# Moving the last high/low split of pair 0's attention outputs ahead of the sort gates' chain

**Profiler page.** How to read it: one execution, slowest core, us unless ns; L and a number is a source line. 1 busy time by engine, 2 the same in 40 slices (tenths; PEclk the granted TensorE clock), 3 DMA queues, 4 the chain that set the end, 5 groups by cost and what they waited for, 6 DMA issues and landing times.

```text
span 483.1 us, 10977 instructions; the slowest of 8 cores (479.9 to 483.1 us)
## 1 busy us (share of the span) xinstructions
PE 468.1 (97%) x3589; PEld 399.6 (83%) x3589; DVE 331.0 (69%) x602; ACT 280.0 (58%) x506; POOL 113.9 (24%) x105
## 2 busy tenths in 40 slices
PE   8899899999999999999999999999999999999994
PEld 8787798988889898898878888888788888888873
DVE  3857778887879868795752425667676677766664
ACT  2657248656686575866776455555555555555542
POOL 4274205004040130301331222222222222222200
PEclk9899999999999999999999999999999999999999
DMA  8943201001010010030120111111111112110003
GB/s 206 303 127 115 79 1 45 2 2 47 2 45 1 2 45 1 3 89 2 26 63 23 31 58 43 45 44 55 55 45 44 45 51 60 44 43 23 1 1 87
DMA packets 12726, 24.28 MB, mean 50 GB/s; under 512 B 1152, under 2 KB 5376, under 8 KB 12544
## 3 DMA queue, kind: packets, MB, share of 16 engines
q1 hardware_dynamic: 12096, 22.42, 15.8%
q10 hardware_dynamic: 576, 1.17, 1.0%
HBM read 20.44 MB, written 1.05 MB: 44 GB/s over the span
## 4 chain that ended last, share of the span: by engine, by line
PE 84%; DVE 7%; issue 3%; ACT 2%; DMA 2%; DVEq 0%; POOL 0%; ACTq 0%; POOLq 0%
PE ps L599 23%; PE ps L601 22%; PE ps L600 22%; PE ps L684 5%; PE ps L762 4%; PE ps L714 3%; PE ps L739 2%; DMA xb<-in_x 2%; PE ps L747 2%; PE ps L729 1%; DVE stats L1043 1%; DVE pr L1133 1%; DVE rmax L1131 1%; PE ps L786 1%; DVE rsum L1142 1%
## 5 line engine op out<-in xcount | busy, mean ns | idle before, releaser
L1003 ACT ACTIVATE slots_l<-ps,consts 128x512 f32<-128x512 f32 x80 | 55.0, 689 | 94.3 <-PE ps L601 93.4
L584 POOL TENSOR_TENSOR mixed_l<-rows_x,mixed_h 128x512 fp32r<-128x512 f32 x40 | 51.8, 1298 | 171.9 <-ACT mixed_h L994 171.9
L1256 DVE TENSOR_TENSOR slots_l<-slots_l 128x512 f32<-128x512 f32 x64 | 44.3, 692 | 55.2 <-ACT slots_l L1003 55.2
L1262 DVE TENSOR_TENSOR wl<-slots_l,wh 128x512 fp32r<-128x512 f32 x80 | 54.9, 686 | 30.5 <-ACT wh L1014 30.5
L599 PE MATMUL ps<-wh,mixed_h 128*128 128x512 f32 x160 | 63.0, 394 | 2.1 <-DVE wl L1262 1.9
L599 PE MATMUL ps<-xh,mixed_h 128*128 128x512 f32 x160 | 62.7, 392 | 0.0
L601 PE MATMUL ps<-wh,mixed_l 128*128 128x512 f32 x160 | 62.6, 391 | 0.0
L600 PE MATMUL ps<-wl,mixed_h 128*128 128x512 f32 x160 | 62.6, 391 | 0.0
L601 PE MATMUL ps<-xh,mixed_l 128*128 128x512 f32 x160 | 62.5, 391 | 0.0
L600 PE MATMUL ps<-xl,mixed_h 128*128 128x512 f32 x160 | 62.3, 389 | 0.0
L579 POOL TENSOR_TENSOR pr<-pr,rinv 128x512 f32<-128x512 f32 x20 | 20.8, 1044 | 150.9 <-DVE rinv L1144 150.9
(11 more groups left out here) (151 smaller groups left out, 946.0 us busy)
## 6 DMA issues: line engine op xcount, KB each, us to landing
rows_x<-in_block_w SPq DMA_DIRECT2D x40, 256.0 KB, 2.6
wst<-in_pair_w SPq DMA_DIRECT2D x8, 512.0 KB, 6.0
rows_x<-slots_l SPq DMA_DIRECT2D x32, 64.0 KB
featw<-in_feat_w SPq DMA_DIRECT2D x1, 1536.0 KB, 18.9
slots_l<-in_x SPq DMA_DIRECT2D x2, 512.0 KB, 13.4
acc<-in_own SPq DMA_DIRECT2D x1, 1024.0 KB, 21.1
out<-acc SPq DMA_DIRECT2D x4, 256.0 KB, 3.0
consts<-in_consts ACTq DMA_DIRECT2D x1, 566.0 KB, 13.3
```

Source lines behind the costliest of these rows:

```text
L584: nc.gpsimd.tensor_tensor(ffn_l[:, k % SLOTS, :], stage[:, k % SLOTS, :], ffn_h[:, k % SLOTS, :].bitcast(F32), ALU.subtract).then_inc(bloc ...
L1003: nc.scalar.activation(hid[:, n % 2, :], psum("h", k, t), ACT.Silu, bias=bias[:, k:k + 1]).then_inc(*free_of(("h", k, t)))
L1256: nc.vector.tensor_tensor(src, src, cwb[:, r % 2, t * FT:(t + 1) * FT], ALU.mult).then_inc(hid_scaled, 1)
L1262: nc.vector.tensor_tensor(gw[:, n % 2, :], hid[:, n % 2, :], gh[:, n % 2, :].bitcast(F32), ALU.subtract).then_inc(g_ready, 1)
```

**Timings so far.**

| what | value |
|---|---|
| time, median of 3 runs | 486.4 us (485.24 to 486.87) |
| the profiled execution | 484.64 us, span of its slowest core 483.1 us |
| spans of the 8 cores | 479.9 to 483.1 us |
| TensorE busy | 468.1 us, 97% of the span |
| VectorE busy | 331.0 us, 69% |
| ScalarE busy | 280.0 us, 58% |
| GpSimd busy | 113.9 us, 24% |
| chain that ended last | TensorE 84%, VectorE 7%, issue 3%, ScalarE 2%, DMA 2% |

**Task.**

```python
q, k, v = heads(x @ w_q), heads(x @ w_k), heads(x @ w_v)         # 16 heads of 64
# heads 0-3 (pairs 0 and 1): attention within a window of three buckets
attn = softmax(einsum('bnie,bnje->bnij', blq, blk_windows))
local_out = einsum('bnij,bnje->bnie', attn, blv_windows)
# heads 4-15 (pairs 2 to 7): buckets of keys are mixed by sort gates
feats = concat([bq.sum(2), bk.sum(2)])                           # sums of each bucket
R = softmax(relu(einsum('bud,bdv->buv', feats, sort_w)))         # the gates
bk2 = concat([einsum('buv,bvtd->butd', R, bk), bk]); bv2 = ...   # mixed keys and values
sink_out = softmax(bq @ bk2 * dh**-0.5) @ bv2
out = concat([local_out, sink_out]) @ w_out + b_out
# mixture of experts: softmax router, top 8 of 64, two shared experts
return x + out + moe
```

**Patch.** Two neighbouring entries of the list change places: the step of the last quarter of pair 0's outputs, `("pv", 0, 3)`, now stands ahead of `("gate",)`. TensorE has no `gate` part, so its instructions keep their order; on VectorE and ScalarE the two parts change places. Nothing is added or taken away.

```diff
           ("feat",), ("op", 0, 1), ("pv", 0, 0), ("logits", 0), ("logit",), ("op", 0, 2),
-          ("gate",), ("pv", 0, 3), ("logits", 1), ("op", 0, 0),
+          ("pv", 0, 3), ("gate",), ("logits", 1), ("op", 0, 0),
           ("ldp", 3), ("turnl", 0), ("op", 0, 3), ("splitw", 2), ("v2", 1, 0), ("s", 1, 0), ("v2", 1, 1), ("s", 1, 1),
```

**After the run.** About level: a run takes 0.26% less time than it did.

With the change the kernel takes 484.73 us (median of 7 runs); before it takes 486.4 us. The ratio is 0.9974 with a 95% interval of 0.9964 to 0.9984, which is about 1.3 us less (0.8 to 1.8): a small gain, clear of the spread, and just inside the band of 0.3%. The ratio leaves out the slow runs (over 500 us: two of the seven before, one of the seven with the change), while the two medians, which lie 1.67 us apart, count them.

A forecast was written before the change was run, and what follows sets the result against it. The prediction took TensorE, busy 97% of the span, to bound the kernel. The wait of 1.21 us removed, less 0.3 us of longer waiting at the mix, gave 0.9 us and 485.5 us, range 484.4 to 486.7.

The forecast's parts named there:

- The term of 1.21 us for the wait that goes: TensorE's idle time ahead of pair 0's last op, until 59.69 us, was to vanish: 1.21 us gained.
- The low part is there at about 57.2 us, ahead of TensorE: Pair 0's last low part (aol) was to be ready at about 57.2 us, before TensorE reaches the last op at 58.48.
- VectorE gains only 0.35 us at the first row maximum of pair 1's softmax, and about 0.9 in all by its copies of pair 2's keys: VectorE was to gain 0.35 us at pair 1's first maximum and 0.53 more at its ScalarE wait, together about 0.9.
- TensorE waits 0.3 us longer at the mix: At about 77.4 us, TensorE's 0.2 us wait for VectorE's copy of pair 2's keys was to grow by 0.3 us.
- The net gain of 0.9 us: Over the whole kernel, 1.21 us gained less 0.3 lost ahead of the mix was to leave 0.9 us.
- The feared way to a slower time: Delayed gates make VectorE limit pair 1's softmax and the mixing, costing TensorE over 1.2 us: 487.9 us; slower by over 0.3%: 0.06.

**Why the prediction was nearly right, and which terms were mis-sized.**

The main cause of the measured gain: in the kernel before, VectorE took the low part of pair 0's last attention outputs only behind the gates' chain, and TensorE stood idle for it 1.21 us ahead of the last output product. With the subtraction ahead of the chain that wait is gone on all eight cores, TensorE is 1.44 us further at pair 1's first transposes (mean of the eight cores, counted from the products of the sort features, which stand ahead of all that the change touches), and after a give-back of 0.6 us at the mix, the products of the gates with pair 2's keys and values some 18 us later, it keeps 0.82 us to the last stage. The kernel went from 486.4 to 484.73 us; the ratio 0.9974 (0.9964 to 0.9984) makes it about 1.3 us.

- **The term of 1.21 us for the wait that goes: right in kind, too small.** The wait did go, and it was VectorE's place in its queue that made it: with ScalarE's copy alone moved ahead of the exponential, the wait stayed 1.2 us and the ratio was 1.0001 (0.9988 to 1.0015). But the step brought 1.44 us on the mean of the cores (1.45 on core 0), not 1.21. The four transposes ahead of the last output product are recorded as 0.60 us, yet with nothing to wait for the product starts 0.36 us after they do (57.91 and 58.27 us). The recorded idle time begins at the end of the transposes, so the 0.24 us of overlap that a wait also destroys aren't in it. The Trainium skill, in "Perfetto Trace Analysis", section "Tensor Engine Instruction (MATMUL, LD_WEIGHTS)", says that the end of a TensorE record is an estimate from the size of the instruction and not an observed one. This trace agrees as far as it goes: the idle time counted from such an end was 0.24 us short.
- **The low part is there at about 57.2 us, ahead of TensorE: right.** The subtraction ran from 56.83 to 57.25 us, on a core whose last products of pair 0's attention outputs started 0.03 us later than before, and TensorE took the last output product at 58.27.
- **VectorE gains only 0.35 us at the first row maximum of pair 1's softmax, and about 0.9 in all by its copies of pair 2's keys: right.** It gained 0.32 us at the maximum and 0.82 at the first of the copies.
- **TensorE waits 0.3 us longer at the mix: right in place, too small.** The wait ahead of the mix went from 0.20 to 0.82 us. The growth is the difference between what TensorE gained (1.45) and what VectorE gained (0.82), 0.63 us; with 1.21 in place of 1.45 and 0.9 in place of 0.82 the prediction got half of it.
- **The net gain of 0.9 us: right, as the error in the wait drops out of it.** TensorE waited for VectorE at the mix before the change too, and in both kernels the mix starts 0.25 us after VectorE's copy has ended. So what is kept there is VectorE's gain alone, and the size of the wait that went is added and taken off again: 1.21 - (1.21 - 0.9) in the forecast, 1.45 - 0.63 as measured. The forecast for VectorE was 0.35 + 0.53 = 0.88 us, rounded to 0.9, and 0.82 us is what the traces hold.
- **That VectorE's backlog, and not the gates' lateness, takes it back: shown.** With two of VectorE's additions behind the gates left out of the changed kernel (1.20 us of its time), the gates ended as late, but the wait at the mix was 0.2 us again and all of the gain stayed (1.44 us at the last mix; ratio 0.9969, 0.9956 to 0.9981). The same two left out of the kernel before moved TensorE by nothing, and VectorE only stood idle 2.00 us instead of 0.80. With two more multiplications in the changed kernel's gates, 0.53 us of VectorE's time as they came out, the distance to the last mix grew by 0.54 us.
- **The feared way to a slower time did not come.** VectorE is the limit of pair 1's softmax, as was feared, but can take back no more than the difference between the two engines' gains; it came to 0.6 of 1.44 us. No sum stands behind the 487.9 us that were forecast for this case; it is the time before plus 0.3%.
- **The time itself.** 485.5 us was forecast and 484.73 measured. Of the 1.3 us (0.8 to 1.8) that the ratio gives, 0.82 are accounted for by the traces, which the interval allows. The other stretches differ from kernel to kernel with the same instructions in them: the mean time up to the feature products was 47.55 us before and 47.93 with the change, and that behind the last stage's first transpose 7.15 and 6.56, but 6.63 with ScalarE's copy alone moved. The slowest cores of the two profiled executions are only 0.1 us apart (483.1 and 483.0 us), since with the change core 7, whose granted clock in the first 46 us was the lowest (0.93), came to the feature products as late as 50.10 us. So the gain can be read from distances on each core and not from one pair of spans. Whether anything of the remaining 0.4 us belongs to the change is open; nothing in the traces ties it to it.

**What to carry to other kernels.**

Where engines take work in a fixed order, look for a short operation that the bottleneck needs next and that stands behind a chain which nobody needs for several us; putting it first adds no work, and here it brought back the whole wait. It is not free for the other engine: VectorE now stands idle for 0.34 us until ScalarE's copy is there, and its chain ends later. Then go down the other engine's queue from there: where it had idle time it catches up, where it had none it hands its delay on, so the net gain here was that of the slower of the two at their next meeting. There look for a buffer as well as for data: TensorE waited for a PSUM bank that VectorE's copy frees. The Trainium skill, in "Perfetto Trace Analysis", section "Optimization Strategies", advises to optimize the engines that block the critical path when the matmul engine waits for them; here less work on VectorE in the same stretch was worth nothing (160.76 us from the feature products to the last mix, 160.75 before) until its order was right, and 0.6 us after that.

**What the runs showed of the hardware.**

A wait of TensorE cost more than its recorded idle time: 1.21 us were recorded and 1.44 us came back on the mean of the eight cores, whose distances agree within 0.04 us, because the next product could have started 0.36 us into a group of transposes that is recorded as 0.60 us. Start-to-start distances show it, idle times don't. In the same way a delay of 0.25 us lay inside a merged group of eight transposes (1.34 us instead of 1.09), and the list of TensorE's waits in that stretch shows only the wait at the mix.

Where TensorE waited for VectorE, it started 0.25 us after the recorded end of the operation that it waited for: at the last output product of pair 0 before (59.44 and 59.69 us), and at the mix before and with the change (77.13 and 77.38, 76.33 and 76.59).
